# Erf and a VectorE step for the experts' gelu, and the later chunks' routing beside the recurrence

**Profile.** One profiled execution on the slowest core, in us unless ns is written; L12 is line 12 of the kernel. 1 busy time (PEld: TensorE's weight loads), 2 busy tenths in 40 slices (PEclk: granted clock), 3 DMA queues, 4 the chain that ended last, 5 costly groups with the idle time before them and its releaser, 6 DMA issues.

```text
span 224.3 us, 7499 instructions; the slowest of 8 cores (222.7 to 224.3 us)
## 1 busy us (share of the span) xinstructions
PE 219.0 (98%) x3045; PEld 194.1 (87%) x3045; DVE 106.8 (48%) x465; ACT 107.6 (48%) x640; POOL 1.6 (1%) x11
## 2 busy tenths in 40 slices
PE   7889999999999999999999999999999999999996
PEld 6779898998888888888888898888888988888885
DVE  0498716577776346545454455454442222222221
ACT  3366602477776445556554454555543333333331
POOL 2000000000000000000000000000000000000000
PEclk9999999999999999999999999999999999999998
DMA  5997000075000000630000001000000010000010
GB/s 145 258 257 297 1 0 0 9 199 181 0 3 6 0 3 3 114 123 4 1 3 3 0 3 51 3 0 4 3 1 3 3 47 3 3 0 3 4 35 15
DMA packets 5126, 10.04 MB, mean 45 GB/s; under 512 B 818, under 2 KB 2276, under 8 KB 4708
## 3 DMA queue, kind: packets, MB, share of 16 engines
q1 hardware_dynamic: 4948, 9.47, 14.9%
q10 hardware_dynamic: 144, 0.09, 0.2%
HBM read 8.48 MB, written 1.07 MB: 43 GB/s over the span
## 4 chain that ended last, share of the span: by engine, by line
PE 91%; DMA 3%; DVE 3%; SPq 1%; issue 1%; ACT 1%
PE up L447 38%; PE rec L447 36%; PE acc L447 17%; DMA w_raw<-w_in 3%; DVE w_lo L887 1%; SPq L396 1%; DVE u L1012 1%; DVE hs_first L1023 0%; ACT w_hi L744 0%; DVE x L1088 0%; PE spare L447 0%; DVE hs_lo L1041 0%; ACT spare L829 0%; SPq L392 0%; DVE hit L936 0%
## 5 line engine op out<-in xcount | busy, mean ns | idle before, releaser
L1093 DVE TENSOR_TENSOR state_parts<-spare,state_parts 128x8 f16<-128x8 f32 x255 | 42.4, 166 | 97.2 <-ACT spare L829 97.1
L829 ACT ACTIVATE spare<-rec 128x8 f32<-128x8 f32 x256 | 41.5, 162 | 91.6 <-PE rec L447 91.6
L447 PE MATMUL rec<-state_parts,wh_hi 128*128 128x8 f16 (+1 forms) x1036 | 65.4, 169 | 0.3 <-ACT spare L829 0.2
L447 PE MATMUL rec<-state_parts,wh_lo 128*128 128x4 f16 x1020 | 64.5, 168 | 0.0
L447 PEld LDWEIGHTS rec<-state_parts,wh_lo 128*128 128x128 f16 x1020 | 42.2, 96 | 20.1
L447 PE MATMUL up<-ones 128*128 128x256 f32 x233 | 47.2, 308 | 0.0
L823 ACT ACTIVATE state_parts<-rec 128x8 f16<-128x8 f32 x255 | 43.9, 172 | 4.4 <-PE rec L447 4.4
L447 PEld LDWEIGHTS rec<-state_parts,wh_hi 128*128 128x128 f16 x1036 | 42.8, 96 | 0.6 <-issue 0.4
L447 PEld LDWEIGHTS up<-ones 128*128 128x128 f32 x233 | 32.7, 188 | 0.0
L447 PE MATMUL up<-x_hi,w_hi 128*128 128x256 f32 x120 | 30.6, 313 | 0.6 <-DVE u L1012 0.4
L447 PE MATMUL up<-x_lo,w_hi 128*128 128x256 f32 x120 | 29.0, 300 | 0.0
(11 more groups left out here) (102 smaller groups left out, 188.8 us busy)
## 6 DMA issues: line engine op xcount, KB each, us to landing
w_raw<-w_in SPq DMA_DIRECT2D x14, 256.0 KB, 8.5
gate_bc<-scratch SPq DMA_DIRECT2D x3, 1024.0 KB, 7.5
x<-x_in SPq DMA_DIRECT2D x4, 256.0 KB, 8.2
out<-x SPq DMA_DIRECT2D x6, 128.0 KB, 2.4
w_raw<-w_in SPq DMA_DIRECT2D x2, 128.0 KB, 3.7
small<-s_in SPq DMA_DIRECT2D x1, 256.0 KB, 10.5
out<-x SPq DMA_DIRECT2D x2, 96.0 KB, 2.0
small<-s_in ACTq DMA_DIRECT2D x1, 92.0 KB, 3.9
```

The costliest lines, as they stand in the source:

```text
L447: return pe.matmul(dst, w, v, start=start, stop=stop, skip_group_check=True)
L829: act.activation(state(t), z(t), ACT.Tanh, scale=1.0 / Z_SCALE).then_inc(h_done, 1)
L1093: dve.tensor_tensor(low_part(t), state(t), high_part(t), ALU.subtract).then_inc(h_lo_done, 1)
```

**Timings so far.**

- median of 3 runs: 226.27 us (225.33 to 309.27)
- the profiled execution: 226.06 us, span 224.3 us
- granted TensorE clock: 0.997 to 1.000 on all cores
- PE busy: 219.0 us (98%), 3045 instructions
- VectorE busy: 106.8 us (48%), 465 instructions
- ScalarE busy: 107.6 us (48%), 640 instructions
- chain that ended last: PE 91%, DMA 3%, DVE 3%
- ScalarE table loads: 4, of 1.28 us each

**Reference program.**

```
# x: (32, 256, 256); moe over tokens, then an RNN over the 256 time steps
shared = (silu(x @ sw1.T) * (x @ sw3.T)) @ sw2.T
s = sigmoid(x @ router_w.T + cond @ router_t_w.T)
topk_idx = top_k(s + router_bias, 2)
gates = s_sel / (sum(s_sel) + eps)          # 0.5 each where the sum is <= eps
H = gelu(einsum('nd,ehd->enh', x, rw1), approximate=False)   # 8 experts
routed = sum over e of combine[:, e] * (H[e] @ rw2[e].T)
x = x + (shared + routed) / 3
h_t = tanh(h_{t-1} @ Wh + x_t @ Wx + b)     # 256 steps in sequence
out = x + h
```

**Patch.** The routed experts' gelu is computed as 0.5 (1 + erf(z / sqrt 2)) z: ScalarE makes the erf, a new operation of VectorE makes (erf + 1) z from it and the PSUM bank, and the product with the gate takes the factor 0.5. A bank of a routed tile is free after VectorE's operation, no longer after ScalarE's. The logits, the sigmoid and the routing of the third and fourth chunks leave the prologue: eight logit matmuls stand in eight steps of the recurrence in place of one large matmul each, the routing operations in later steps, and their gates go out in a second transfer. The prologue's lists are put in a new order: three splits of down weights move into it, and splits of the second chunk's first weights and of its tokens move behind the first chunk's squashes.

```
-ROUTE_TILES = [(0, TILES_OF), (TILES_OF, ALL_TILES)]
+ROUTE_TILES = [(0, TILES_OF), (TILES_OF, 2 * TILES_OF), (2 * TILES_OF, ALL_TILES)]
+PASSES = len(ROUTE_TILES)
...
-LOGIT_OPS, ROUTER_OPS = 1, [22, 21]
+LOGIT_OPS, ROUTER_OPS = 1, [22, 21, 21]
+LOGIT_STEPS = (0, 2, 4, 6, 8, 12, 16, 20)
...
-TURN_STEP = 1
+TURN_STEP = 2
+COPY_LAG = 2
...
-        free = RATE + (t < MORE_STEPS)
+        free = RATE + (t < MORE_STEPS) - (t in LOGIT_STEPS)
...
-            dve.setdefault(gate + 2, []).append(("half_silu", b))
+            dve.setdefault(gate + 2, []).append(("half", b))
...
-            made.append(tile + 2)
+            dve.setdefault(tile + 2, []).append(("half", b))
+            made.append(tile + 3)
...
-    wants = [(("split", len(FIRST_SPLITS) + b), BLOCK_STEPS[1][UNITS.index(f"D{b}") * UNIT_MMS]) for b in range(BLOCKS)]
+    wants = [(("split", len(FIRST_SPLITS) + b), BLOCK_STEPS[1][UNITS.index(f"D{b}") * UNIT_MMS])
+             for b in range(EARLY_D, BLOCKS)]
...
+def routing_steps():
+    steps = [LOGIT_STEPS[-1] + 2]
+    t = steps[0] + 2
+    while len(steps) < ROUTER_OPS[-1]:
+        busy = (any(t in DVE_WORK[c] for c in range(CHUNKS)) + (t in DVE_LATER) + (t % GROUP == ADD_SLOT))
+        steps += [t] * (2, 1, 0, 0)[busy]
+        t += 1
+    return steps
...
-    "D3 T14 T15 left4 spread3 left5 left6 logits1 left7 left8 left9 logits2 left10 left11 right4 logits3 right5 right6 "
+    "D3 T14 T15 left4 spread3 left5 left6 logits1 left7 left8 left9 left10 left11 right4 right5 right6 "
     "right7 right8 start right9 right10 right11 inputs"
 ).split()
 FIRST_ACT = (
-    "x0 squash0 split0 scores0 squash1 split1 squash2 split2 squash3 split3 squash4 split4 squash5 x1 split5 split6 "
-    "split7 squash6 squash7 squash8 squash9 bias squash10 wh squash11 wx scores1 gelu"
+    "x0 squash0 split0 scores0 squash1 split1 squash2 split2 squash3 split3 squash4 split4 squash5 split5 squash6 "
+    "squash7 squash8 squash9 bias squash10 wh squash11 wx x1 split6 split7 scores1 split8 split9 split10"
 ).split()
 FIRST_DVE = (
-    "low_x0 half_silu0 product0 cond pick time_bias first_route0 low0 first_route1 first_route2 first_route3 "
-    "first_route4 half_silu1 first_route5 first_route6 product1 low1 first_route7 first_route8 half_silu2 "
-    "first_route9 first_route10 product2 low2 first_route11 first_route12 half_silu3 first_route13 first_route14 "
+    "low_x0 half0 product0 cond pick time_bias first_route0 low0 first_route1 first_route2 first_route3 "
+    "first_route4 half1 first_route5 first_route6 product1 low1 first_route7 first_route8 half2 "
+    "first_route9 first_route10 product2 low2 first_route11 first_route12 half3 first_route13 first_route14 "
     "product3 low3 first_route15 first_route16 first_route17 first_route18 first_route19 first_route20 "
-    "first_route21 low4 low_x1 split_gates low5 low6 low7 product4 product5 product6 product7 bias product8 "
-    "product9 product10 product11 wh residual0 later_route0 later_route1 later_route2 later_route3 later_route4 later_route5 "
-    "later_route6 later_route7 later_route8 later_route9 later_route10 later_route11 residual1 later_route12 "
-    "later_route13 later_route14 later_route15 later_route16 later_route17 later_route18 later_route19 "
-    "later_route20"
+    "first_route21 half4 low4 half5 split_gates low5 half6 half7 product4 product5 half8 product6 half9 product7 bias product8 "
+    "half10 product9 half11 product10 product11 wh later_route0 later_route1 later_route2 later_route3 later_route4 later_route5 "
+    "later_route6 later_route7 residual0 low_x1 later_route8 later_route9 later_route10 later_route11 later_route12 "
+    "later_route13 later_route14 later_route15 later_route16 later_route17 later_route18 later_route19 later_route20 low6 "
+    "residual1 low7 low8 low9 low10"
 ).split()
...
+ROUTING_STEPS = routing_steps()
+LAST_TURN = ROUTING_STEPS[-1] + 2
...
+        turned, bias_bank = [spare[1], up[2], rec[1]], rec[0]
+        turned_gates = [rec[0], spare[0], rec[1][:, TOK:]]
+        first_gates = turned_gates[0]
...
-                    pe.wait_ge(act_done, SHARED + 7)
+                    pe.wait_ge(half_done, SHARED + 7)
                 for i in range(TILES_OF):
-                    n = i if c == 0 else (c - 1) * TILES_OF + i
                     for k in range(KT):
-                        ins = mm(turned[c > 0][:, n * EXPERTS:(n + 1) * EXPERTS], x[:, c, k, i * P:(i + 1) * P],
-                                 small[:, RW + k * EXPERTS:RW + (k + 1) * EXPERTS], n == 0 and k == 0)
+                        ins = mm(turned[c][:, i * EXPERTS:(i + 1) * EXPERTS], x[:, c, k, i * P:(i + 1) * P],
+                                 small[:, RW + k * EXPERTS:RW + (k + 1) * EXPERTS], i == 0 and k == 0)
                 ins.then_inc(logits_done, 1)
+            def later_logit(n):
+                tile, k = divmod(n, KT)
+                c, i = 2 + tile // TILES_OF, tile % TILES_OF
+                if tile % TILES_OF == 0 and k == 0:
+                    pe.wait_ge(x_loaded[c], 16)
+                ins = mm(turned[2][:, tile * EXPERTS:(tile + 1) * EXPERTS], x[:, c, k, i * P:(i + 1) * P],
+                         small[:, RW + k * EXPERTS:RW + (k + 1) * EXPERTS], n == 0)
+                if n == len(LOGIT_STEPS) - 1:
+                    ins.then_inc(logits_done, 1)
             def turn_gates(i):
...
                 else:
-                    pe.wait_ge(hs_done, SHARED + 4)
-                    ins = pe.transpose(later_gates[0:LATER_TILES * EXPERTS, 0:P],
-                                       per_token["comb"][:, TILES_OF:, :].rearrange("p t e -> p (t e)"),
+                    a, b = ROUTE_TILES[i]
+                    if i == 1:
+                        pe.wait_ge(hs_done, SHARED + 4)
+                    ins = pe.transpose(turned_gates[i][0:(b - a) * EXPERTS, 0:P],
+                                       per_token["comb"][:, a:b, :].rearrange("p t e -> p (t e)"),
                                        small[:, EYE:EYE + P])
                 ins.then_inc(comb_turned[i], 1)
...
-                        pe.wait_ge(act_done, back * BLOCKS + prev - SHARED + 1)
+                        pe.wait_ge(half_done, back * BLOCKS + prev - SHARED + 1)
                     elif prev % 2:
                         pe.wait_ge(hs_done, back * BLOCKS + prev // 2 + 1)
                     else:
-                        pe.wait_ge(u_done, back * SHARED + prev // 2 + 1)
+                        pe.wait_ge(half_done, back * BLOCKS + prev // 2 + 1)
...
+                if c == 1 and m == 0:
+                    pe.wait_ge(comb_copied, PASSES - 1)
...
+                if t == LAST_TURN:
+                    turn_gates(2)
                 for c in range(1, CHUNKS):
                     moe(c, t)
+                if t in LOGIT_STEPS:
+                    later_logit(LOGIT_STEPS.index(t))
...
-                    ins = act.activation(g[b][:, :], up_bank(c, tile), ACT.Gelu)
+                    ins = act.activation(g[b][:, :], up_bank(c, tile), ACT.Erf, scale=math.sqrt(0.5))
...
-                if what == "gelu":
-                    act.activation(probe[:, :], probe[:, :], ACT.Gelu)
...
+                if t == ROUTING_STEPS[0] + 1:
+                    scores(2)
...
-                    dve.wait_ge(logits_done, (1, CHUNKS)[i])
+                    dve.wait_ge(logits_done, i + 1)
...
+            def copy_gates(i):
+                dve.wait_ge(comb_turned[i], 1)
+                a, b = ROUTE_TILES[i]
+                dve.tensor_copy(comb_t[i][:, :], turned_gates[i][0:(b - a) * EXPERTS, 0:P]).then_inc(comb_copied, 1)
...
-            def half_silu(c, j):
-                dve.wait_ge(act_done, c * BLOCKS + j + 1)
-                if j >= 2:
-                    dve.wait_ge(hs_done, c * BLOCKS + j - 1)
-                dve.scalar_tensor_tensor(out=u[j % 2][:, :], in0=g[j][:, :], scalar=1.0, in1=up_bank(c, 2 * j),
-                                         op0=ALU.add, op1=ALU.mult).then_inc(u_done, 1)
+            def half(c, b):
+                dve.wait_ge(act_done, c * BLOCKS + b + 1)
+                if b < SHARED:
+                    if b >= 2:
+                        dve.wait_ge(hs_done, c * BLOCKS + b - 1)
+                    into, tile = u[b % 2], 2 * b
+                else:
+                    into, tile = g[b], b + SHARED
+                dve.scalar_tensor_tensor(out=into[:, :], in0=g[b][:, :], scalar=1.0, in1=up_bank(c, tile),
+                                         op0=ALU.add, op1=ALU.mult).then_inc(half_done, 1)
...
-                    dve.wait_ge(act_done, c * BLOCKS + b + 1)
+                    dve.wait_ge(half_done, c * BLOCKS + b + 1)
                     halves = [v.rearrange("p (s n) -> p s n", s=2) for v in (into, g[b][:, :])]
                     gates = spread[e].rearrange("p (s n) -> p s n", s=2) if c == 0 else gate_bc[c % 2][:, :, e, :]
```

(54 more changed lines are left out.)

**Predicted.** TensorE was taken to bound both stages, the prologue and the recurrence. The sum was 226.3 - 1.6 (logits) + 0.4 (bank) + 0.1 (hand-over) + 0.5 (logits in recurrence) + 0.4 (collisions) = 226.1 us, range 224.7 to 228.2 us.

**After the run.** Run time went down by 0.6%.

The changed kernel takes 224.59 us (median of 7 executions, 224.43 to 225.56). The ratio to the kernel before is 0.994, with a 95% interval of 0.991 to 0.997: about 1.3 us less, certainly less, and well under 2%.

A forecast was written before the change was run, and what follows sets the result against it.

The forecast's parts named there:

- The logits leave the path: Prologue, TensorE's chain: logits of the third and fourth chunks, two pieces of 0.79 us, leave it; 1.58 us saved.
- The bank that VectorE frees later: Prologue: an expert's PSUM bank, freed by a VectorE step, comes free near 22.2 us for a 21.65 us tile; 0.4 us added.
- The hand-over to the recurrence: Before the first state: VectorE's four added weight splits may delay the hand-over; 0.1 us added.
- the price of the recurrence: Recurrence: eight steps trade a matmul for an fp32 logit, 0.06 us each, 0.5 us; VectorE collisions, 0.4 us.
- collisions on VectorE: Recurrence: routing and new steps share VectorE's gap of some 0.2 us behind the state's low part; 0.4 us added.
- The strongest way to a slower kernel: Recurrence: about 45 steps each delay the state's low part by 0.12 us; 5.4 us more, 231.5 us; slower by over 2%: 7%.

The follow-up runs named there:

- the move alone: Against the kernel before: later chunks' logits and routing moved beside the recurrence, gelu in one ScalarE operation, tanh(z/2) for their scores; 224.08 us, ratio 0.989.
- the run with gelu and sigmoid in the recurrence: Against the kernel with logits and routing moved and one-operation gelu: true sigmoid in place of tanh(z/2) for the later chunks' scores; 307.63 us, ratio 1.360.
- the run where TensorE waited some 1.97 us for a residual: Against the changed kernel: third and fourth chunks' logits, scores and routing back in the prologue, VectorE's first residual behind all logits; 320.23 us median of 4.

**Why the prediction was right in its verdict and wrong in its sum.**

The main cause, stated outright: two pieces of fp32 logits, those of the third and fourth chunks, 0.79 us each, left the prologue, where TensorE's chain has hardly a gap, and went beside the recurrence, whose time did not grow (180.72 us before, 180.62 us after). The prologue from the gates' split to the second state fell from 20.36 to 18.56 us when the logits and their routing were moved and the gelu was left as it was (with tanh in place of the sigmoid for the moved scores, so that no table changed); that kernel took 224.08 us. The erf and its VectorE step, with the logits left in the prologue, cost 0.83 us there; that kernel took 227.45 us, 1.007 of the time before. Together they make the 0.96 us that the changed prologue is shorter, most of the gain of 1.3 us (0.7 to 1.9) by the ratio.

- The forecast was 226.1 us, in a range of 224.7 to 228.2 us, with 90% for a change within 2%. The change stayed within 2%; the range held only just: 226.3 us times the ratio of 0.994 is 224.9 us, while the median itself, 224.59 us, lies 0.1 us under the low end. The sum had 0.2 us for a gain of about 1.3 us, and its errors partly cancel: 1.0 us of costs that did not come and 0.2 us too little for the logits, against 0.4 us too little for the bank.
- The logits leave the path: 1.58 us were forecast, 1.80 us were measured with the move alone. The place was right and the size slightly low. The forecast counted the two pieces alone; the 44 other matmuls between and behind them also went from 8.78 to 8.58 us.
- The bank that VectorE frees later, one expert tile's: 0.4 us were forecast. The right place, mis-sized: the term measured 0.83 us (3.54 less 2.71 us from the gates' split to the first routed product, with the new step and without it). TensorE stood idle for 0.56 us, and VectorE's step held the next tile's start. The forecast's own times, a bank free near 22.2 us for a tile due at 21.65 us, make that wait; it rounded them down to 0.4 us. It had nothing for what follows the wait, some 0.26 us: the tile's six matmuls hold the chain for 0.97 us, where six in a row of twelve hold half of 1.42 us. With that step moved into VectorE's idle time ahead of the gates' split, the stretch from that split to the first routed product was 2.71 us again, and nothing was taken back later. The whole kernel's time, 224.62 us, is too coarse to show it.
- The hand-over to the recurrence: 0.1 us were forecast, none was seen. From the second residual to the second state's low part all kernels take 3.36 us.
- The step that failed is the price of the recurrence, 0.5 us for the logits and 0.4 us for collisions on VectorE. The 180.72 us before are 180.62 us after. The logit was priced at 0.2 us by its row in the prologue; in a step it lengthens the chain by 0.12 us (0.32 less 0.20 us) and takes the place of a matmul of some 0.14 us (0.57 us for four). That matmul is not paid for later either: the recurrence ends in matmuls without use, and there are 225 of them in place of 233. On VectorE, a new step and a routing operation together fit in a period of 0.71 us; three operations overran it once, by 0.15 us.
- That the recurrence got no longer at all is luck in part. One period of 0.99 us of the kernel before is 0.71 us after, which nobody forecast and whose reason was not followed up. Without its 0.28 us the moved work and the new steps would have cost some 0.2 us, an estimate (0.28 less the 0.10 us that the recurrence is shorter), still far from 0.9 us. The strongest way to a slower kernel, about 45 steps each longer by 0.12 us, 5.4 us in all, did not come about; that 0.12 us had no row behind it.

The Trainium skill, "ScalarE: Activation LUTs", section "Table sets: the hidden batching unit", lists tanh and erf in the sigmoid's set and gelu in another. The traces agree: one table load with tanh, sigmoid and erf, four before, with gelu.

**What to carry to other kernels.**

Ask of each piece of work which stretch it stands in: in a stretch where one engine's chain has no gap it costs its full length; beside a recurrence whose steps hold matmuls without use, now or later, it can be free. Price an operation by the period of the stretch that it goes to, not by its duration in the one that it leaves. An operation that frees a buffer belongs ahead of work that can wait, and a rewrite of a function can be worth nothing in itself, even cost something, and still make a move possible, by keeping to one table.

**What the runs showed of the hardware that was not expected.**

- **A fall of TensorE's clock, with and without a return.** In the run with gelu and sigmoid in the recurrence, core 0's granted clock was 1.00 up to 57 us, 0.95 from 57 to 58 us and 0.50 from there on, in every window up to 300 us, though TensorE was busy for all of 60 to 300 us. TensorE had been busy for 5.99 of the 6 us up to 56 us and for 0.82 of the next 2 us. A loss of 2.4 us became one of 83.6 us (307.63 less 224.08), on all eight cores and in all five executions. In the run where TensorE waited some 1.97 us for a residual ahead of the recurrence, on every core, three cores stayed at 1.00. Four fell to 0.50 between 40.0 and 40.5 us and were at 1.00 again from 44 us on. Core 1 fell near 41.1 us and stayed at 0.50 to the end, at 318.5 us. The four that came back still had large matmuls of the prologue to run when the clock fell, up to about 42 us; on core 1, and in the run with gelu and sigmoid, the recurrence was beginning or running. Whether that decides it was not tried. The Trainium skill, "TensorE: Matmul & The Clock Gate", section "Part 1: The HAM clock gate", has activity release the clock. The traces agree on the four cores that came back and not on those that stayed at 0.50 while busy without a pause; there the measurement decides.
- **The same fall without any such edit.** In 4 of 21 executions of the kernel before, made beside the experiments, one or two cores ended at a mean clock of 0.59, and the kernel took 308 to 310 us. None of the 7 executions of the changed kernel did, too few to say that it is free of it.
- **A change of table cost its load and little else.** The two held the states up by 1.28 us (1.99 less 0.71) and 1.15 us (1.86 less 0.71). The Trainium skill, "ScalarE: Activation LUTs", section "What ACT_TABLE_LOAD costs", gives 1283 ns for the load, as here, and some 1380 ns of drain for every switch; these two delays leave no room for the drain.
